# Gated cross-attention with a mixture of experts: second normalisation moved to ScalarE into one of three outboxes, maxima turned later, PV ahead of the score block

### What is the reference?

```python
# x (32, 128, 128), ctx (32, 128, 256), mask (32, 128); 8 heads of 16; 8 experts, 2 per token; all float32
src = (ctx @ W_src.T + b_src) * mask[:, :, None]           # keys and values
tgt = (layernorm(x) @ W_tgt.T + b_tgt) * mask[:, :, None]  # queries
attn = softmax(where(mask == 0, -inf, q @ k.T / 4))
x = x + tanh(g_xattn) * (concat([layernorm(x), attn @ v]) @ W_out.T + b_out)
xf = layernorm(x)                                          # the second normalisation
probs = softmax(xf @ router_w.T); topv, topi = top_k(probs, 2)
h = gelu(einsum('td,edh->teh', xf, w1)); y = einsum('teh,ehd->ted', h, w2)
x = x + tanh(g_ffn) * sum over the two picks of topv / (sum(topv) + 1e-9) * y
```

### What does the change do?

VectorE no longer writes the second normalisation to a buffer of its own. ScalarE writes it straight into the first half of an outbox at step k = 3 (scale and bias per row, the product of the two made by GpSimd), and copies it once into the second half at k = 1, where two copies were made before. There are three outboxes, not two. TensorE turns the maxima behind the group's products (for k = 0 ahead of the group's work, behind the query products), ScalarE's copy of them moves accordingly, and PV comes ahead of the score block. VectorE takes both halves' maxima at the start of the step after the score block. The small product `tw` is made by a two-tensor operation in place of one with a per-row scalar, and the pieces of the routing and the first plan are spread over other places.

```diff
-    return G % 2, G // 2
+    return G % BOXES, G // BOXES          # BOXES = 3
@@ gpsimd, k == 2
+                    nc.gpsimd.tensor_tensor(mr2[:, :], nm2[:, :], rs2[:, :], ALU.mult).then_inc(s_mr2, 1)
@@ scalar: step
+                G = group(g, LAG_ROUTE)
+                if k == 1 and G is not None:
+                    box = outbox(G)[0]
+                    act.wait_ge(s_x2n, GROUP * G + GROUP)
+                    nc.scalar.activation(xr[:, box, 1, :, 0:D], xr[:, box, 0, :, 0:D],
+                                         ACT.Copy).then_inc(s_xr, 1)
...
-                    for i in range(2):
-                        nc.scalar.activation(xr[:, box, i, :, 0:D], x2n[:, :, :],
-                                             ACT.Copy).then_inc(s_xr, 1)
+                if k > 0:
+                    copy_maxima(g, k)      # k == 0: ahead of the copies of the group
+                    # then the copy oT<-ps_o of PV, which stood at the end of the step
...
+                G = group(g, LAG_OUT)
+                if k == 3 and G is not None:
+                    box, used = outbox(G)
+                    act.wait_ge(s_mr2, G + 1)
+                    act.wait_ge(s_x2, G + 1)
+                    wait(act, s_send[box], SEND * used)
+                    for b in range(GROUP):
+                        nc.scalar.activation(
+                            xr[:, box, 0, b, 0:D], xs[:, bass.ds(GROUP * G + b, 1), :].rearrange("p o d -> p (o d)"),
+                            ACT.Identity, bias=mr2[:, b:b + 1], scale=rs2[:, b:b + 1]).then_inc(s_x2n, 1)
                 # then exponent(n, NEAR, ...)
@@ vector: routing, third()
-                    then(nc.vector.tensor_scalar(tw[:, :], tinv[:, :], tgates[:, 1:2], None, ALU.mult))
+                    then(nc.vector.tensor_tensor(tw[:, :], tinv[:, :], tgates[:, 1:2].broadcast_to([128, GROUP]),
+                                                 ALU.mult))
@@ vector: step
                 n = sequence(g, k, LAG_SCORE + 1)
                 if n is not None:
+                    dve.wait_ge(s_sc, n + 1)
+                    highest(n, FAR, s_max_far)      # stood at the end of the step before
                     wait(dve, s_exp_near, n)
                     highest(n, NEAR, s_max)
...
+                G = group(g - 1, LAG_ROUTE)
+                if k == 0 and G is not None and not in_slots(G):
+                    parts[3]()                      # stood in k == 3
...
-                G = group(g, LAG_OUT)
                 if k == 3 and G is not None:
-                    for b in range(GROUP):
-                        nc.vector.tensor_scalar(
-                            x2n[:, b, :],
-                            xs[:, bass.ds(GROUP * G + b, 1), :].rearrange("p o d -> p (o d)"),
-                            nm2[:, b:b + 1], rs2[:, b:b + 1], ALU.add, ALU.mult).then_inc(s_x2n, 1)
+                    parts[2]()                      # stood ahead of the query copy
@@ tensor: step
+            def turn_maxima(g, k):                  # the transpose that stood ahead of the query products
+                ...
                 # ... query products
+                if k == 0:
+                    turn_maxima(g, k)
                 # ... group's transposes and products
-                n, m = sequence(g, k, LAG_SCORE), sequence(g, k, LAG_ST)
-                if n is not None or m is not None:
-                    score_block(n, m)
+                if k > 0:
+                    turn_maxima(g, k)
                 # ... PV of sequence(g, k, LAG_PV)
+                n, m = sequence(g, k, LAG_SCORE), sequence(g, k, LAG_ST)
+                if n is not None or m is not None:
+                    score_block(n, m)
```

More of the change, by code:

```diff
@@ L75 @@
 KQ = 4
+BOXES = 3
 PER_OF = {9: 3, 10: 3, 11: 3, 12: 3}
@@ L242, in gated_cross_attention_moe @@
         rs2 = sb("rs2", [128, GROUP])
-        x2n = sb("x2n", [128, GROUP, D])
+        mr2 = sb("mr2", [128, GROUP])
         x2nT = sb("x2nT", [128, GROUP, T])
@@ L263, in gated_cross_attention_moe @@
         pos = sb("pos", [128, 2, GROUP])
-        posi = sb("posi", [128, 2, 2, GROUP], I32)
-        xr = sb("xr", [128, 2, 2, GROUP, ROW])
+        posi = sb("posi", [128, BOXES, 2, GROUP], I32)
+        xr = sb("xr", [128, BOXES, 2, GROUP, ROW])
         total = sb("total", [128, EXPERTS])
@@ L380, in gated_cross_attention_moe @@
         s_rs2 = sem("s_rs2")
+        s_mr2 = sem("s_mr2")
         s_x2n = sem("s_x2n")
@@ L389, in gated_cross_attention_moe @@
         s_pos = sem("s_pos")
-        s_send = [sem(f"s_send{i}") for i in range(2)]
+        s_send = [sem(f"s_send{i}") for i in range(BOXES)]
         s_pads = sem("s_pads")
@@ L520, in scattered @@
                 sp.wait_ge(s_plan, PLANNED[stage])
-                for G in range(STAGES[stage] - 2, STAGES[stage]):
+                for G in range(STAGES[stage] - BOXES, STAGES[stage]):
                     i, used = outbox(G)
@@ L598, in step @@
                                             ALU.pow).then_inc(s_rs2, 1)
+                    pool.wait_ge(s_rs2, G + 1)
+                    pool.wait_ge(s_nm2, G + 1)
+                    nc.gpsimd.tensor_tensor(mr2[:, :], nm2[:, :], rs2[:, :], ALU.mult).then_inc(s_mr2, 1)
                 G = 0 if (g, k) == (0, 3) else group(g, 1) if k == 0 and g > 1 else None
@@ L625, in scatter @@
                     pool.wait_ge(s_rt, ROUTE * G + ROUTE)
-                    pool.wait_ge(s_xr, 2 * G + 2)
+                    pool.wait_ge(s_xr, G + 1)
                     settled()
@@ L674, in _, with copy_maxima @@
             nc.scalar.activation(tgates[:, :], gates, ACT.Tanh).then_inc(s_gate, 1)
+            def copy_maxima(g, k):
+                n = sequence(g, k, LAG_ST)
+                if n is not None:
+                    act.wait_ge(s_maxTp, n + 1)
+                    wait(act, s_sc, n)
+                    nc.scalar.activation(maxT[:, n % 2, :], ps_xT[:, T:2 * T], ACT.Copy,
+                                         scale=-1.0).then_inc(s_maxT, 1)
             def normalise(G, seqs_of):
@@ L733, in step @@
                     nc.scalar.activation(flat(onT[:, :, :]), ps_turned(G)[:, :], ACT.Copy).then_inc(s_onT, 1)
[L734 to L737, removed]
-                    for i in range(2):
-                        nc.scalar.activation(xr[:, box, i, :, 0:D], x2n[:, :, :],
-                                             ACT.Copy).then_inc(s_xr, 1)
+                if k > 0:
+                    copy_maxima(g, k)
+                n = sequence(g, k, LAG_PV)
+                if n is not None:
+                    act.wait_ge(s_pv, n + 1)
+                    wait(act, s_o, n)
+                    nc.scalar.activation(flat(oT[:, :, :]), ps_o[:, 0:2 * T], ACT.Copy).then_inc(s_oT, 1)
                 G = group(g, 0)
@@ L755, in step @@
                     exponent(n, NEAR, near_heads, s_exp_near)
[L756 to L760, removed]
             each_step(step)
@@ L1073, in count_full, with end_full @@
                     slots_of_total(1, 1, ALU.is_ge)
+                def end_full():
                     then(nc.vector.tensor_tensor(
@@ L1077, in count_full, with sum_up @@
                     then(nc.vector.tensor_reduce(ends[:, eight(0)], upto[:, :, :], AX.X, ALU.add))
+                    hop(0)
                 def pass_ends():
-                    hop(0)
                     slots_past(first, last, 0, 1)
+                def sum_up():
+                    sums(first, last, 1, sexp, sgone)
                 def write():
-                    sums(first, last, 1, sexp, sgone)
                     written(first, last, iota128[:, first:last])
                     assert planned[0] == PLANNED[0]
-                return count_full, pass_ends, write
+                return count_full, end_full, pass_ends, sum_up, write
             def middle_plan():
@@ L1169, in step @@
                 if n is not None:
+                    dve.wait_ge(s_sc, n + 1)
+                    if n == 0:
+                        dve.wait_ge(s_zero, 3)
+                    highest(n, FAR, s_max_far)
                     wait(dve, s_exp_near, n)
@@ L1203, in step @@
                     parts[1]()
-                    parts[2]()
                 n = sequence(g, k, LAG_PROJ)
@@ L1221, in step @@
                     nc.vector.tensor_tensor(x1, ps_proj[:, 3 * T:4 * T], x1, ALU.add).then_inc(s_xo, 1)
[L1222 to L1229, removed]
-                G = group(g, LAG_OUT)
-                if k == 3 and G is not None:
[L1232 to L1235, removed]
-                    for b in range(GROUP):
-                        nc.vector.tensor_scalar(
-                            x2n[:, b, :],
-                            xs[:, bass.ds(GROUP * G + b, 1), :].rearrange("p o d -> p (o d)"),
-                            nm2[:, b:b + 1], rs2[:, b:b + 1], ALU.add, ALU.mult).then_inc(s_x2n, 1)
+                G = group(g, LAG_ROUTE)
+                if k == 3 and G is not None:
+                    parts[2]()
```

(19 more changed lines are left out.)

### Where does the old version spend its time?

The page is one execution under the profiler, slowest core; times in us unless marked ns, Lnnn a source line. Parts: engine busy times, 40 slices in busy tenths (PEclk is TensorE's granted clock), DMA queues, the critical chain, the costliest instruction groups (busy, mean ns, idle before and its releaser), DMA issues.

```text
span 361.6 us, 10965 instructions
## 1 busy us (share of the span) xinstructions
PE 307.1 (85%) x3633; PEld 275.5 (76%) x3633; DVE 223.8 (62%) x941; ACT 185.0 (51%) x448; POOL 199.8 (55%) x259
## 2 busy tenths in 40 slices
PE   2799999979969969798486999799899999999930
PEld 2677877857857758586364898799899999999930
DVE  3557676786795867958936869633684333334653
ACT  3277766755746736555367353554644444444400
POOL 3432333221746756645525378677777876556670
PEclk9999999998989989989987699899999999999995
DMA  7435513120131211570134122221145442319255
GB/s 225 130 103 166 189 31 89 29 79 16 54 97 45 69 31 52 144 203 22 41 74 108 30 69 73 74 71 52 49 101 119 126 117 64 83 41 357 81 149 174
DMA packets 41237, 34.61 MB, mean 96 GB/s; under 512 B 5044, under 2 KB 36950, under 8 KB 41184
## 3 DMA queue, kind: packets, MB, share of 16 engines
q1 hardware_dynamic: 33152, 23.62, 23.8%
q0 software_dynamic: 4320, 8.47, 7.0%
q10 hardware_dynamic: 3712, 1.84, 1.8%
HBM read 22.35 MB, written 12.01 MB: 95 GB/s over the span
## 4 chain that ended last, share of the span: by engine, by line
PE 77%; issue 9%; DVE 7%; POOL 2%; DMA 2%; ACT 1%; POOLq 0%; SPq 0%; DVEq 0%; ACTq 0%
PE ps_sc L1529 17%; PE ps_proj L1542 9%; PE ps_o L1542 8%; PE ps_proj L1413 4%; PE ps_o L1491 4%; PE ps_proj L1416 4%; PE ps_sc L1377 4%; PE ps_sc L1389 3%; PE ps_sc L1372 3%; PE ps_o L1425 2%; PE ps_xT L1433 2%; PE ps_tail L1466 2%; PE ps_proj L1438 2%; PE ps_proj L1439 2%; PE ps_xT L1407 2%
## 5 line engine op out<-in xcount | busy, mean ns | idle before, releaser
L648 POOL DMA_INDIRECT picked<-yo,xg x71 | 72.1, 1016 | 16.3 <-issue 11.5
L1529 PE MATMUL ps_sc<-xt,w1c 128*128 128x128 f32 x568 | 78.7, 284 | 1.8 <-DVE w1c L1288 1.0
L1529 PEld LDWEIGHTS ps_sc<-xt,w1c 128*128 128x128 f32 x568 | 72.4, 200 | 2.6 <-issue 1.9
L630 POOL DMA_INDIRECT rows<-xr,posi x64 | 63.2, 988 | 18.1 <-issue 17.5
L783 ACT ACTIVATE probT<-ps_sc 128x512 f32<-128x512 f32 x71 | 42.4, 597 | 45.8 <-PE ps_sc L1529 44.9
L581 POOL TENSOR_TENSOR kblk<-kT,headcol 128x256 f32<-128x256 f32 x32 | 19.6, 612 | 78.0 <-ACT kT L716 76.3
L1162 DVE TENSOR_REDUCE rowmax<-ps_sc 128x4 f32<-128x512 f32 x64 | 44.0, 687 | 26.8 <-PE ps_sc L1393 26.1
L684 ACT ACTIVATE probT<-ps_sc,pencol 128x512 f32<-128x512 f32 x64 | 44.0, 687 | 26.8 <-PE ps_sc L1393 23.1
L1542 PE MATMUL ps_proj<-w2s,probT 128*128 x288 | 39.8, 283 | 0.0
L1542 PE MATMUL ps_o<-w2s,probT 128*128 x280 | 37.1, 275 | 0.0
L1542 PEld LDWEIGHTS ps_proj<-w2s,probT 128*128 128x128 f32 x288 | 36.8, 200 | 0.0
(11 more groups left out here) (163 smaller groups left out, 637.3 us busy)
## 6 DMA issues: line engine op xcount, KB each, us to landing
xg<-rows SPq DMA_DIRECT2D x71, 65.0 KB, 1.9
ctxs<-ctxT SPq DMA_DIRECT2D x32, 128.0 KB, 2.2
xs<-x SPq DMA_DIRECT2D x8, 256.0 KB, 3.3
maskbc<-mask SPq DMA_DIRECT2D x8, 256.0 KB, 4.1
w1s<-w SPq DMA_DIRECT2D x4, 512.0 KB, 4.0
w2s<-w SPq DMA_DIRECT2D x8, 256.0 KB, 4.4
maskbc<-picked SPq DMA_DIRECT2D x4, 512.0 KB, 6.0
out<-xs ACTq DMA_DIRECT2D x6, 256.0 KB, 2.3
```

What stands on the lines that cost most here:

```text
L630: nc.gpsimd.indirect_dma_start(out=rows, out_offset=bass.IndirectOffsetOnAxis(ap=posi[:, i, pick, b:b + 1], axis=0), in_=xr[:, i, pick, b, ...
L648: nc.gpsimd.indirect_dma_start(out=picked, out_offset=bass.IndirectOffsetOnAxis(ap=xg[:, r, D + 1:D + 2].bitcast(I32), axis=0), in_=yo[:, ...
L1529: last = nc.tensor.matmul(ps_score[j % DEEP][:, c * 128:(c + 1) * 128], w1c[:, j % DEEP, c * 128:(c + 1) * 128], xt[:, j % XRING, :], star ...
```

### What were the times without the change?

| | |
|---|---|
| median of 3 runs | 363.1 us (361.74 to 363.13) |
| the profiled execution, its own time | 363.47 us |
| its span in the profile | 361.6 us, granted TensorE clock 0.944 |
| TensorE busy (matmul) | 307.1 us, 85% of the span |
| VectorE / ScalarE / GpSimd busy | 223.8 / 185.0 / 199.8 us |
| chain that ended last, by engine | PE 77%, issue 9%, DVE 7%, POOL 2%, ACT 1% |

### What was predicted before the run?

TensorE's waits for the maxima at group turns were taken to bound attention: 8 us plus 5 us saved, 5 us taken back for ScalarE, net 8 us, so 363.1 us becomes 355 us, range 348 to 362.

### Faster or slower?

Faster: a run takes 6.3% less time than it did.

The changed kernel takes 340.1 us (median of 4 runs, 337.84 to 340.93), the kernel before 362.6 us (4 runs): a ratio of 0.937, 95% interval 0.932 to 0.942, 22.5 us less. The prediction was 355 us, 8 us less, in a range from 348 to 362.

A forecast was written before the change was run, and what follows sets the result against it.

The forecast's parts named there:

- which wait: Attention steps, 60 to 200 us: nearly all TensorE idle time stands before the transpose of the maxima, 16.4 us in 11 places.
- less wait: Group turns, 60 to 200 us: 8 us from six turns plus 5 us from the slow product, 13 us at most.
- the amount taken back for ScalarE: ScalarE's four normalisations ahead of the NEAR exponential delay the next NEAR maximum: 0.8 us in each of six groups, 5 us.
- the slow product: VectorE's product tw, 1.85 us in three groups at the turn: moved and remade, it saves 1.6 us each, 5 us.
- The way to the slower side: NEAR exponential delayed 1.96 us in seven groups (14 us), later FAR maximum, product still slow: near 369 us; chance slower 0.12.

### Why was the prediction wrong: right wait, but its price and its cause mis-sized?

**The main cause of the outcome.** TensorE waited at each turn from k = 3 to k = 0 (from one group of four sequences to the next) for the row maxima, which stood behind a queue of group work on VectorE, and in the kernel before each of these waits was followed by matmuls at half clock. The change takes nearly all of it away. From 81.7 us, where both kernels stand at the same step, to the expert stage the time falls from 109.6 to 88.2 us: TensorE's idle time from 17.5 to 4.6 us, its busy time for the same matmuls from 92.1 to 83.6 us, its mean clock from 0.92 to 1.00.

**Right: which wait.** The prediction took the transpose of the maxima, with 16.4 us of waits between 60 and 200 us, as what bounds the attention steps. These waits fell to 1.8 us, and the gain came in those steps: 21.4 of 23.5 us of the span. The 13 us that it forecast as "less wait", before it took anything back, is what TensorE's idle time fell by (13.0 us). In part that is luck, since the work order, which it gave no time of its own, has a share in it.

**Wrong: the clock had no term.** This is the step that failed most: the sum priced a wait by its length. In the kernel before, the matmuls behind a wait of 2.77 us ran at 0.52 of the clock for 3.4 us, and their durations were in the trace: 1.06 us for a group of four, against 0.61 us elsewhere. Filling the waits with matmuls that nothing reads, with the maxima coming no earlier, brought 362.4 us to 357.1 us. In the attention stretch TensorE's busy time fell by 8.4 us, as much as the whole forecast.

**Wrong: the amount taken back for ScalarE.** The prediction took back 5 us, 0.8 us a group, because the four normalisations stand ahead of the NEAR exponential (that of the second half of the heads), on which the next maximum waits. The delay itself came: at the turn to g = 6 of the changed kernel VectorE idled 0.80 us for that exponential. But it fell on VectorE and not on TensorE, whose transpose of the maxima now comes later and did not wait there; TensorE's whole idle time in the 88.2 us is 4.6 us, and the one long wait for the maxima in it (1.48 us) stands behind other work of VectorE. Relieving VectorE alone, with ScalarE normalising in the same place and TensorE's order as before, gave 347.8 us, 14.1 us less. With the normalisation put back on VectorE in the changed kernel the time was 341.8 us, not less than 340.1. So no charge of 5 us is left for TensorE. With the clock's 8.4 us and the 2.1 us of the expert stage, this 5 us is what lies between the forecast of 8 us and the 23.5 us of the span.

**Wrong: the reason for the slow product, though its term was about right.** The prediction gave 1.6 us in three turns to the product tw (a routing product of 128x4 on VectorE), moved and remade as another operation. The other form alone left it at 1.81 us and the kernel at 360.7 us against 362.4. Moved behind the maxima alone, it was short, but a normalisation of 2.11 us took its place, and the kernel was at 358.4 us against 363.9. With GpSimd's addition of the output bias cut from 128 to 8 columns the time was 354.0 us against 361.9, and the longest product was 0.46 us. GpSimd's addition of 1.28 us held the product or, with the product away, the normalisation behind it. In the change the product takes 0.27 us on average in the steps where it took 1.85 us. It starts when the addition has 0.3 us or less left: in two of the three it takes 0.32 us and still ends within 0.03 us of it.

**Mis-sized: what the order gives.** The prediction gave the later transpose of the maxima, and PV (probabilities times values) ahead of the score block as a cover for ScalarE's copy of the turned maxima, no term of their own. The order alone, on the kernel before, gave 354.9 us against 361.9, though its five turns still waited 11.8 us. In the changed kernel the maxima turned early cost 9 us (349.3), and PV behind the score block on both engines cost 9.5 us (349.6). Each made alone on the kernel before, VectorE's shorter queue gave 14.1 us and the order 7.0 us, together 21.1 of the 22.5 us. Inside the queue the pieces do not add up: with the new order in place, the normalisation or the third routing part put back alone cost under 2 us, but with both put back (and the old form of tw, two outboxes and the old places of the first plan's pieces) the kernel took 354.9 us, 14.8 us more than the change.

**The way to the slower side** in the prediction was that a late NEAR exponential and a later FAR maximum hold everything up, for 369 us. A NEAR exponential that is really late does that: with PV behind the score block on TensorE alone, ScalarE waited 67.8 us for PV ahead of it, and the kernel took 377.5 us. In the change it is not late. The FAR maximum's move was a gain: put back, it gave 344.0 us.

What stays open: the changed kernel with the product's old form, with the third routing part back at k = 3, or with the normalisation back on VectorE took 341.7 to 342.0 us, 1.6 to 1.9 us over its median; their intervals overlap the change's, so none of the three is shown to cost anything. What the third outbox is worth was not measured by itself: ScalarE waited 3.5 us for a send's DMA with VectorE's queue relieved and two boxes, and not at all in the change. And in the expert stage TensorE's busy time fell by 3.8 us at a mean clock of 0.96 in place of 0.93, of which only 2.1 us came out at the end; where the rest went was not followed.

### What carries over to other kernels?

Price a wait of TensorE by its length and by the durations and the granted clock of the matmuls in the microseconds behind it; if they run at half rate, the wait costs more than it shows, and removing it can return both. When a tiny instruction is long in some rounds only, look at what the neighbouring engine ends at the same moment before changing the instruction: moving it may only hand the hold to the next one. And when the order of work is changed on one engine, change it in the queues that feed it too: the same exchange cost 9.5 us with both engines in step and 37 us with one.

### What did the runs show of the hardware?

- A VectorE product of 128x4 took 1.82 us where it otherwise took 0.23 us, and ended within 0.04 us of a GpSimd addition of 128x512 (1.28 us) that had started 0.5 us after it. A VectorE operation on two tensors and one with a per-row scalar were held alike. GpSimd had an indirect send of 0.96 us right ahead of the addition; cutting the addition alone was enough to end the hold.
- The length of a wait alone did not decide whether TensorE's clock fell. In the kernel before it went to 0.50 behind waits of 1.14, 2.77, 2.73, 2.64 and 3.42 us; with GpSimd's addition made small it stayed at 1.00 behind waits of 1.14, 1.18, 1.39 and 1.05 us, and with the order alone changed behind 2.31 and 2.36 us, but not behind 2.42 us.
- The fall can come late. With the product's form changed, the transpose behind a wait of 2.71 us took 0.30 us, at the full rate, and the clock went to 0.50 only 1.2 us after it had started. So the first matmul behind a wait does not tell whether the clock falls.
- Eight matmuls of 128x128 that nothing reads, added at each turn, made the kernel 5.3 us faster (362.4 to 357.1 us), with the clock at 1.00 behind all five turns.
